# A graph kernel whose initial semaphore increments and one constant are made by GpSimd, not VectorE

## The chip, the cores and the metric

The kernel runs on one core of a Trainium2 chip. The metric is the device time of one execution in microseconds (us), the median of several runs. Before the change it is 3369.89 us, the median of 3 runs (3369.68 to 3379.23).

## The reference

A graph has N = 6250 nodes with 96 features each and E = 206250 edges, sorted by destination. Two layers are computed, each followed by a layer norm:

```python
def mean_agg(x):                       # layer 0
    return segment_sum(x[src], dst) * inv_deg
neigh1 = mean_agg(x); neigh2 = mean_agg(neigh1)
x = layernorm(x + 0.5 * neigh1 + 0.5 * neigh2)

e = concat([x[src], edge_attr])        # layer 1, per edge
messages = gelu(e @ mW1 + mb1) @ mW2 + mb2
gates = sigmoid(gelu(e @ gW1 + gb1) @ gW2 + gb2)
aggregated = segment_sum(messages * gates, dst)
h = x + gelu(concat([x, aggregated]) @ uW1 + ub1) @ uW2 + ub2
x = layernorm(x + layernorm(h) * ln_g + ln_b)
```

## The kernel before, in words

It is written out by hand: every engine has its own program, and semaphores alone order them against each other. There is no planner.

**Prologue.** GpSimd makes two ramps of numbers and an identity matrix, VectorE fills constants and converts the ramps, and the lists of destinations and sources are loaded, turned by TensorE and reduced to keys of tiles.

**First pass (layer 0, first mean).** Edges stand in tiles of 128; 24 tiles make a chunk. For 56 chunks (`NCC`) VectorE compares each tile's keys with a ramp (`ol`, L1476, and `okey`, L1483), which gives two matrices of zeros and ones; TensorE multiplies them (L827) into counts of node pairs in PSUM; ScalarE copies these to SBUF as a slab (L1137), SyncE stores the slab to HBM (L543); and TensorE multiplies the slab before with the nodes' features (L834). `okey` has 6 buffers (`HOTS`), so VectorE can be six tiles ahead of TensorE. A part of the edges is gathered by GpSimd row by row (L693), matched by VectorE (L1420) and multiplied by TensorE (L854, L866). `over_chunks` (L488) writes chunks 0 to 3 out, then a loop whose turn is four chunks (its 12 turns end in 11 taken jumps back), then chunks 52 to 55 out.

**Second pass** loads the slabs back and multiplies them with the first mean; again a loop of four chunks a turn. **Third pass** (layer 1) goes over 202 groups of 8 tiles in a loop whose turn is five groups: GpSimd gathers rows (L733), VectorE adds the edge part (L1804), ScalarE applies gelu. An epilogue updates the nodes.

**Increments.** Many semaphores count how often a buffer has been freed. Since all buffers are free at first, VectorE begins with 26 `sem_inc` instructions (L1269 to L1282) that set these counts, right after its constants (L1256 to L1266).

**Where the loops lie in the programs.** Counting the instructions of each engine's program as the source builds it (marks for jump targets left out, the first instruction is 1), VectorE's loops are: first pass, instructions 257 to 577, a turn of 321; second pass, 903 to 993; third pass, 1302 to 1508. GpSimd's third-pass loop is 645 to 691. SyncE's third-pass loop is 136 to 339, and ScalarE's is 310 to 457. An instruction handled by the engine's sequencer alone (a wait, an increment, register arithmetic, a jump) counts like any other.

Of the kernel before, what the change touches and what calls it, by code (L numbers as in the profile page):

```python
# [58 lines left out]
HOTS = 6  # L59
SLABS = 4  # L60
# [3 lines left out]
GB = CT // GT  # L64
# [23 lines left out]
def bass_gnn(nc, x, src, dst, ea, w_node, w_edge, w_msg2, w_gate2, b_gate2, w_upd1x, w_upd1a, b_upd1,  # L88
# [12 lines left out]
    with ExitStack() as ctx:  # L101
        def sb(name, shape, dt=F32):
            return ctx.enter_context(nc.sbuf_tensor(name, shape, dt))

        def sem(name):
            return ctx.enter_context(nc.semaphore(name))
# [164 lines left out]
        minus_half = sb("minus_half", [P, C])  # L271
# [61 lines left out]
        hot_used = sem("hot_used")  # L333
        key_copied = sem("key_copied")
        evacuated = sem("evacuated")
        slab_stored = [sem(f"slab_stored{k}") for k in range(SLABS)]
# [12 lines left out]
        count1, count2 = CountPass("c1"), CountPass("c2")  # L349
# [13 lines left out]
        wide = WidePairs("w")  # L363
# [13 lines left out]
        gath = Gathered("g")  # L377
# [20 lines left out]
        pass3 = EdgePass("p3")  # L398
# [255 lines left out]
        def _(pool):  # L654
            nc.gpsimd.iota(step_i, pattern=[[-QW, CP]], base=0, channel_multiplier=1).then_inc(s_pool_const, 1)
            nc.gpsimd.iota(iota_i, pattern=[[1, 2 * KB]], base=0, channel_multiplier=0).then_inc(s_pool_const, 1)
            nc.gpsimd.memset(ident[:], 0.0).then_inc(s_pool_const, 1)
            pool.wait_ge(s_pool_const, 3)
            nc.gpsimd.affine_select(out=ident[:], in_=ident[:], compare_op=ALU.not_equal, fill=1.0, base=0,
                                    pattern=[[-1, P]], channel_multiplier=1).then_inc(s_pool_const, 1)  # L660

            def rest_of_x(c):
                pool.wait_ge(split1.top, c + 1)
                if c >= 2:
                    pool.wait_ge(split1.bottom, c - 1)
                nc.gpsimd.tensor_tensor(rests[c % 2][:, :, :], x_of(c), x3_of(c, 0), ALU.subtract).then_inc(split1.rest, 1)
# [586 lines left out]
        @block.vector  # L1253
        def _(dve):

            nc.vector.memset(minus_half[:, :], -0.5)  # L1256
            nc.vector.memset(x3[:, :, :, D:XS], 0.0)
            nc.vector.memset(low[:, NQ * QT:NTP], 0.0)
            nc.vector.memset(key[:, NQ * QT:NTP], 0.0)
# [5 lines left out]
                nc.vector.memset(span_to.rearrange("p (q t) -> p q t", t=QT)[:, :, t], float(b))  # L1265
            nc.vector.memset(ones[:, :], 1.0).then_inc(s_ones, 1)  # L1266
            dve.wait_ge(s_ones, 1)

            for free in (*pass3.row_free, pass3.window_added, pass3.more_added):  # L1269
                dve.sem_inc(free, 1)  # L1270
            dve.sem_inc(hot_used, HOTS)
            dve.sem_inc(evacuated, 2)
            for free in slab_stored:
                dve.sem_inc(free, 16)
            for ps in (count1, count2):
                dve.sem_inc(ps.multiplied, SLABS)
                for free in (ps.collected, ps.placed, ps.added):
                    dve.sem_inc(free, 2)
            dve.sem_inc(wide.added, 1)
            dve.sem_inc(gath.used, GB)  # L1280
            for free in (gath.collected, gath.placed, gath.added):
                dve.sem_inc(free, 1)  # L1282

            step, n = steps(dve, s_pro, 0)

# [650 lines left out]
```

## Time and profile before

| | |
|---|---|
| median of the runs | 3369.89 us |
| the profiled execution, its own time | 3371.44 us |
| its span, from first to last instruction | 3369.6 us |
| TensorE busy | 2450.3 us (73%) |
| VectorE busy | 2086.3 us (62%), 4697 instructions |
| GpSimd busy | 2215.3 us (66%) |
| ScalarE busy | 828.3 us (25%) |
| instruction transfers, queue q14 | 85 packets, 0.70 MB |

PE is TensorE, PEld its loading of weights, DVE is VectorE, ACT is ScalarE, POOL is GpSimd, SP is SyncE. L1476 is line 1476 of the kernel. Waits, increments, register operations and jumps are not counted as busy. "issue" is idle time in which the engine waited for nothing that the profile shows.
### The profile page before, as it was taken

The numbers are of one execution on the slowest core, as the hardware profiler recorded it, in microseconds if no ns is written. First come the engines' busy times: TensorE is split into PE (matmuls) and PEld (weight loads), VectorE is DVE, ScalarE is ACT, GpSimd is POOL, SyncE is SP. The second block draws the span as 40 slices with busy tenths as digits, with TensorE's granted clock in tenths as the row PEclk, the third lists the DMA queues.
The fourth block names the chain that finished last, engine by engine and source line by source line (L and its number), as shares of the span: only waits on it lengthen the run. The fifth ranks groups of instructions, "written<-read, shape, count | busy, mean of one in ns | idle before, by whom it ended". The sixth has DMA issues, their size and how long they took to land. (4 is left out here: it accounts for less than half of the span.)

```text
span 3369.6 us, 64896 instructions
## 1 busy us (share of the span) xinstructions
PE 2450.3 (73%) x15525; PEld 2070.0 (61%) x15526; DVE 2086.3 (62%) x4697; ACT 828.3 (25%) x1135; POOL 2215.3 (66%) x2222
## 2 busy tenths in 40 slices
PE   4998999998999985666666666666666666666665
PEld 3766666676777765555565555555555555555653
DVE  9988988897333345555555555555555555555557
ACT  4444444454000002212112122122121121221211
POOL 5664645520777735777777777777777777777755
PEclk6999999999999987777777777777777777777777
DMA  6443434431887733333333333333333333333321
GB/s 151 154 168 138 163 140 154 145 143 52 316 286 273 271 120 100 94 95 95 94 95 95 94 95 95 94 95 94 95 95 94 95 95 94 95 95 94 95 68 29
DMA packets 215483, 417.02 MB, mean 124 GB/s; under 512 B 81203, under 2 KB 167196, under 8 KB 202062
## 3 DMA queue, kind: packets, MB, share of 16 engines
q0 software_dynamic: 103104, 198.02, 22.7%
q1 hardware_dynamic: 107950, 216.27, 18.4%
q10 hardware_dynamic: 4320, 1.65, 0.2%
q14 instruction: 85, 0.70, 0.1%
q8 instruction: 24, 0.39, 0.1%
HBM read 317.63 MB, written 98.11 MB: 123 GB/s over the span
## 5 line engine op out<-in xcount | busy, mean ns | idle before, releaser
L733 POOL DMA_INDIRECT room<-hidden_table,idx x1572 | 1488.3, 947 | 492.7 <-issue 491.8
L1036 PE MATMUL psum<-w_edge_sb,ea_sb 128*128 128x192 f32 x3232 | 921.9, 466 | 480.2 <-DVE room L1804 478.5
L1036 PEld LDWEIGHTS psum<-w_edge_sb,ea_sb 128*128 128x128 f32 x3232 | 851.9, 288 | 504.1 <-DVE room L1804 487.3
L834 PE MATMUL psum<-x,room 128*128 128x291 bf16 (+1 forms) x5488 | 771.2, 289 | 10.0 <-DVE x L1578 5.8
L693 POOL DMA_INDIRECT room<-x_table,row_index x480 | 525.4, 1094 | 355.6 <-PE psum L854 193.6
L1175 ACT ACTIVATE room<-room 128x768 f32<-128x768 f32 x404 | 336.1, 842 | 1397.7 <-DVE room L1804 1152.8
L834 PEld LDWEIGHTS psum<-x,room 128*128 128x128 f16 x5488 | 537.9, 98 | 171.7 <-DVE x L1578 7.1
L1804 DVE TENSOR_TENSOR room<-room,psum 128x768 f32<-128x768 f32 (+1 forms) x404 | 359.2, 930 | 408.6 <-DMA room<-hidden_table,idx 395.4
L1017 PE MATMUL psum<-ol,room 128*97 128x64 f32 x3224 | 337.7, 261 | 256.4 <-DVE ol L1825 255.9
L1017 PEld LDWEIGHTS psum<-ol,room 128*97 128x97 f32 x3224 | 313.8, 176 | 322.9 <-issue 277.5
L1137 ACT CAST room<-psum 128x784 f16<-128x784 f32 x448 | 362.0, 812 | 393.2 <-PE psum L827 392.3
L1483 DVE TENSOR_SCALAR okey<-iota_key,key_now 128x392 f16<-128x392 f16 (+2 forms) x1344 | 390.8, 351 | 8.1 <-PE psum L827 7.3
L827 PE MATMUL psum<-okey,ol 128*128 128x392 f16 (+2 forms) x2240 | 350.7, 287 | 62.0 <-DVE okey L1483 61.0
L827 PEld LDWEIGHTS psum<-okey,ol 128*128 128x128 f16 x2240 | 202.7, 99 | 142.6 <-DVE okey L1483 43.4
L1476 DVE TENSOR_TENSOR ol<-iota_lo,low_now 128x768 f16<-128x768 f16 x224 | 215.3, 961 | 44.1 <-issue 43.7
L1815 DVE TENSOR_REDUCE gate_dot<-psum 128x8 f32<-128x768 f32 x202 | 193.4, 957 | 7.0
L1811 DVE TENSOR_TENSOR psum<-room,psum 128x768 f32<-128x768 f32 x202 | 193.0, 955 | 0.1
L1755 DVE TENSOR_TENSOR acc<-acc,psum 97x64 f32 x202 | 44.8, 222 | 188.0 <-issue 185.4
L1743 DVE TENSOR_TENSOR psum<-psum,local 128x512 f32<-128x512 f32 x202 | 141.3, 699 | 28.6
L1825 DVE TENSOR_TENSOR ol<-psum,gate 128x512 f32<-128x512 f32 x202 | 139.7, 692 | 21.0
L1450 DVE COPY summed<-psum 128x97 f32<-128x97 f32 (+1 forms) x112 | 28.5, 254 | 191.3 <-PE psum L834 180.7
L1800 DVE TENSOR_TENSOR room<-key,psum 128x192 f32<-128x192 f32 x40 | 14.2, 354 | 197.9 <-DMA key<-hidden_table 197.9
(209 smaller groups left out, 1258.3 us busy)
## 6 DMA issues: line engine op xcount, KB each, us to landing
counts<-room SPq DMA_DIRECT2D x52, 1568.0 KB, 5.6
room<-counts SPq DMA_DIRECT2D x52, 1568.0 KB
key<-hidden_table SPq DMA_DIRECT2D x3000, 0.8 KB
key<-hidden_table ACTq DMA_DIRECT2D x2120, 0.8 KB
ea_sb<-in_ea SPq DMA_DIRECT2D x202, 128.0 KB, 2.5
room<-hidden_table,idx POOLq DMA_INDIRECT x1572
room<-x_table,row_index POOLq DMA_INDIRECT x480
hidden_table<-room SPq DMA_DIRECT2D x7, 672.0 KB, 3.5
```

Of the source, the lines that this page charges most:

```text
L693: pool.indirect_dma_start(row_of(t), None, x3_tables[p], bass.IndirectOffsetOnAxis(ap=row_index[:, at:at + 1].bitcast(U32), axis=0),).then ...
L733: pool.indirect_dma_start(hid[:, k, t, 0:D2], None, hidden_table, bass.IndirectOffsetOnAxis(ap=idx[:, k, t:t + 1].bitcast(U32), axis=0),). ...
L827: mm = nc.tensor.matmul(psum[:, first + b, (a - b * BL) * NT:(e - b * BL) * NT], ol_t, okey_t[:, odd + (a - lo) * NT:odd + (e - lo) * NT], ...
L834: mm = nc.tensor.matmul(psum[0:CW, bank, 0:3 * width], slab[:, t * CW:(t + 1) * CW], x3[:, t, :, 0:width], start=(t == 0), stop=(t == NT - 1))
L1017: mm = nc.tensor.matmul(win_ps, rhs_rows(k, t), hot[:, t, :], start=(t == 0), stop=(t == tiles_of(g) - 1))
L1036: mm = nc.tensor.matmul(pre_ps[h][:, t, :], ea_sb[:, k, h * P:h * P + P], w_edge_sb[:, t, :], start=True, stop=True)
L1137: nc.scalar.copy(slab[:, :, q * QW:(q + 1) * QW].rearrange("p h (b l) -> p h b l", b=2), counted(2 * (q % 2))).then_inc(evacuated, 1)
L1175: nc.scalar.activation(part, part, ACT.Gelu).then_inc(hidden_done, 1)
L1476: nc.vector.tensor_tensor(ol[:, T // OLT, :, :], iota_lo[:, :].unsqueeze(1).to_broadcast([P, OLT, P]), low_now[:, k % 2, T:T + OLT].unsque ...
L1483: nc.vector.tensor_scalar(okey[:, T % HOTS, 0:n_], iota_key[:, from_:from_ + n_], key_now[:, k % 2, T:T + 1], None, ALU.is_equal).then_inc ...
L1804: nc.vector.tensor_tensor(part, part, pre_ps[h][:, t0_:, :], ALU.add).then_inc(pre_added, 1)
L1815: nc.vector.tensor_reduce(gate_dot[:, :], prod_ps, AX_X, ALU.add).then_inc(gate_dotted, 1)
```

## The change

The memset of `minus_half` and all 26 increments move from the head of VectorE's program into the head of GpSimd's: the memset behind GpSimd's own memset of `ident`, the increments behind its affine_select. VectorE's program has 27 instructions fewer ahead of its first loop, GpSimd's has 27 more ahead of its first wait for another engine.

```diff
             nc.gpsimd.memset(ident[:], 0.0).then_inc(s_pool_const, 1)
+            nc.gpsimd.memset(minus_half[:, :], -0.5)
             pool.wait_ge(s_pool_const, 3)
             nc.gpsimd.affine_select(...)
+            for free in (*pass3.row_free, pass3.window_added, pass3.more_added):
+                pool.sem_inc(free, 1)
+            pool.sem_inc(hot_used, HOTS)
+            pool.sem_inc(evacuated, 2)
+            for free in slab_stored:
+                pool.sem_inc(free, 16)
+            for ps in (count1, count2):
+                pool.sem_inc(ps.multiplied, SLABS)
+                for free in (ps.collected, ps.placed, ps.added):
+                    pool.sem_inc(free, 2)
+            pool.sem_inc(wide.added, 1)
+            pool.sem_inc(gath.used, GB)
+            for free in (gath.collected, gath.placed, gath.added):
+                pool.sem_inc(free, 1)
...
         def _(dve):
-            nc.vector.memset(minus_half[:, :], -0.5)
             nc.vector.memset(x3[:, :, :, D:XS], 0.0)
...
             dve.wait_ge(s_ones, 1)
-            (the same 26 increments, as dve.sem_inc)
             step, n = steps(dve, s_pro, 0)
```

## Rows read from the trace of the kernel before

**Rows 1.** Busy time by stage: stretch, its length, engines' busy us, PEclk, DMA share, GB/s

```profile
core 0: us, PE busy (x) PEld busy (x) DVE busy (x) ACT busy (x) POOL busy (x), PEclk, DMA share, GB/s
...
148.00:752.30 604.30, 550.40 (x4293) 408.79 (x4291) 530.72 (x1617) 284.85 (x353) 291.88 (x240) 0.97 0.42 148
...
1333.00:3250.00 1917.00, 1219.33 (x6288) 1130.97 (x6288) 1076.23 (x1614) 382.52 (x591) 1449.58 (x1534) 0.74 0.36 95
```

**Rows 2.** Waits from 148 to 752 us: in total, times, longest, all us

```profile
DVE ol L1476 <- issue: 43.7, 11, 4.1
...
PE psum L827 <- DVE okey L1483: 27.4, 11, 2.6
...
PE psum L866 <- DVE acc L1462: 17.6, 11, 1.7
...
PE psum L854 <- DVE stage L1420: 8.2, 11, 0.8
DVE okey L1483 <- PE psum L827: 6.7, 15, 0.7
```

**Rows 3.** VectorE's timeline across the first loop's first jump back: start, length

```profile
147.58 0.27 DVE L1440 TENSOR_TENSOR acc<-acc,psum 97x112 f32 x1 [0.57 <-issue]
151.74 0.96 DVE L1476 TENSOR_TENSOR ol<-iota_lo,low_now 128x768 f16<-128x768 f16 x1 [3.89 <-issue]
```

**Rows 4.** The same across a jump back of the second pass's loop

```profile
914.89 1.09 DVE L1420 TENSOR_TENSOR stage<-psum,key 128x896 f16<-128x896 f32 x1 [0.41 <-issue]
```

**Rows 5.** DMA queues, 148 to 752 us: packets, MB, share

```profile
q14 instruction: 57, 0.47, 0.3%
```

**Rows 6.** DMA queues, 1385 to 3240 us: all queues that moved anything

```profile
q0 software_dynamic: 71197, 145.92, 30.4%
q1 hardware_dynamic: 60398, 27.92, 5.5%
q10 hardware_dynamic: 4106, 1.56, 0.4%
```

**Rows 7.** Four stretches: 148.3 to 150.2, 155.2 to 156, 162.1 to 163.1, 752.5 to 753.5

```profile
q14 instruction: 2, 0.02, 3.8%
...
q14 instruction: 1, 0.01, 2.4%
...
q14 instruction: 1, 0.01, 2.8%
...
q14 instruction: 1, 0.01, 3.3%
```

**Rows 8.** Single turns of the first pass's loop, from jump to jump

```profile
148.03:202.91 54.88, 49.90 (x393) 37.14 (x391) 48.07 (x147) 25.89 (x32) 28.91 (x24) 0.97 0.43 151
202.91:259.13 56.22, 51.42 (x393) 37.91 (x391) 48.29 (x147) 25.89 (x32) 28.02 (x24) 0.94 0.42 147
...
535.37:589.03 53.66, 48.54 (x393) 36.45 (x391) 47.63 (x147) 25.89 (x32) 29.01 (x24) 1.00 0.44 154
...
259.13:313.91 54.78, 49.68 (x393) 35.77 (x391) 49.61 (x147) 25.98 (x32) 26.64 (x24) 1.00 0.43 151
```

**Rows 9.** Stretches cut where the granted clock changes

```profile
148.03:154.20 6.17, 3.47 (x27) 2.17 (x24) 2.46 (x5) 1.88 (x3) 0.00 (x0) 1.00 0.48 198
154.20:157.60 3.40, 2.92 (x13) 1.92 (x14) 3.40 (x12) 1.37 (x2) 0.00 (x0) 0.51 0.29 120
...
208.80:215.60 6.80, 6.02 (x26) 3.95 (x27) 5.69 (x17) 2.43 (x3) 0.00 (x0) 0.50 0.15 60
```

**Rows 10.** The prologue's timeline, VectorE, ScalarE and GpSimd

```profile
1.29 0.17 DVE L1266 MEMSET ones<- 128x128 f32 x1
...
3.99 0.30 DVE L1288 CAST iota<-room 128x128 f32<-128x128 int32 x1 [2.53 <-issue]
...
5.79 1.00 DVE L1301 CAST local<-room 128x1616 f32<-128x1616 int32 x1
...
18.92 1.41 ACT L1097 CAST x<-x_nm 128x672 bf16<-128x672 f32 x2 [2.57 <-DMA x_nm<-in_x]
...
2.04 0.29 POOL L659 TENSOR_SCALAR_AFFINE_SELECT ident<-ident 128x128 f32<-128x128 f32 x1 [0.17 <-POOL ident L657]
19.76 1.85 POOL L666 TENSOR_TENSOR t<-x_nm,x 128x672 f32<-128x672 f32 x1 [17.43 <-ACT x L1097]
```

**Rows 11.** The load of the destinations: KB, median us from issue to landing

```profile
room<-in_dst SPq DMA_DIRECT2D x1, 808.0 KB, 5.0
```

**Rows 12.** Waits in the third pass, 1382 to 3240 us

```profile
POOL room L733 <- issue: 452.5, 1484, 0.3
...
DVE room L1804 <- DMA room<-hidden_table,idx: 369.6, 129, 3.4
```

More of the change, by code:

```diff
@@ L1267, in _ @@
             dve.wait_ge(s_ones, 1)
[L1269 to L1282, printed above, removed]
             step, n = steps(dve, s_pro, 0)
```

## The prediction

> **What bounds the kernel now.** I first read busy time by stage. The first pass's loop takes 604.3 us, in which TensorE is busy 550.4 us and VectorE 530.7 us [rows 1]: both are nearly full, each feeds the other through six buffers, and GpSimd (291.9 us) and ScalarE have room. The third pass takes 1917 us, with GpSimd busy 1449.6 us [rows 1] and otherwise mostly between its gathers [rows 12]. I looked at the waits of the first loop next, since the change touches VectorE's program ahead of it. The longest wait of VectorE there is for nothing the profile shows: 43.7 us in 11 waits at L1476 [rows 2]. Eleven is the number of taken jumps back of the loop. The timeline shows one of them: VectorE ends L1440 at 147.85 us and starts the next turn at 151.74 us [rows 3]. A jump back in the second pass's loop, with the same kinds of register operations around it, costs 0.41 us [rows 4]. So 3.5 us of each 3.97 us are something special to the first loop.
>
> The view of DMA queues says what. Between 148 and 752 us there are 57 packets of instructions on q14 [rows 5], 0.47 MB, so 8.2 KB each; in the 1855 us of the third pass's steady state, where four engines run loops, there is none at all [rows 6]. Two packets come right at the jump and before VectorE resumes, one 6 us later, one in the next stretch [rows 7], and this repeats: five a turn make 55 of the 57. VectorE's first loop is thus fetched anew in every turn, and VectorE stands still until its first piece is there.
>
> **Why this loop and not the others.** I placed the packets on VectorE's program by its sequencer instructions, each of which has a time in the trace. In straight code and in the loop, a packet comes when VectorE reaches instruction 321, 449 or 577, give or take a few; ScalarE's come at 64, 192, 320 and 448. So a piece is 128 instructions, VectorE's pieces begin at 65, 193, 321, 449, 577 and so on, and reaching one triggers the fetch of the next. At 752.5 us, when the loop is left without a jump, the packet for reaching 577 comes too [rows 7]. The turn of 321 instructions, 257 to 577, therefore touches four pieces (from 193, 321, 449, 577), the last with one instruction, the jump itself, and that one triggers a fifth fetch. The third-pass loop of VectorE, 1302 to 1508, touches three pieces (from 1217, 1345, 1473), triggers a fourth, and never fetches again [rows 6]. Four pieces stay, five do not. I call reach the distance from a loop's first instruction to the last edge of a piece inside it. Reach 320 misses (first pass). Reach 171 (VectorE, third pass) and 201 (SyncE's third-pass loop, 136 to 339 with its edge at 337) hit.
>
> **The change part by part.**
>
> *The shift of VectorE by 27.* The first loop goes to 230 to 550. Its edges are 321 and 449; 577 is outside by 27 instructions. It touches three pieces (from 193, 321, 449) and triggers a fourth, as the third-pass loop does. Reach: 449 - 230 = 219. If this hits, VectorE loses 11 x (3.97 - 0.41) = 39.2 us of standing still [rows 2, 4]. What of it is on the path? TensorE waits at that point for `okey`, 27.4 us in 11 waits, and then 0.75 us each for the gathered matches, 8.2 us [rows 2], which come late since VectorE does. Between its waits TensorE runs without a gap. Freed of the stall, VectorE comes 3.56 us earlier and TensorE 2.5 us, so VectorE is 1.06 us earlier against TensorE, more than the 0.75 us: both waits go, 35.6 us. The 17.6 us at L866 [rows 2] stay: there TensorE needs a sum that VectorE can make only after TensorE has freed buffers. VectorE itself waits for TensorE 6.7 us [rows 2] and gains 39.2 us, so it isn't late next; TensorE is the bound of a turn by a small margin.
>
> *The clock.* The granted clock of turns is 0.97, 0.94 or 1.00 [rows 8], of two levels 1.0 and 0.5, and in the trace each fall comes 5 to 8 us after a jump back, behind the gap in which TensorE stood, and lasts 3.4 or 6.8 us [rows 9]. Turns at 1.00 with gathers took 53.66 and 54.78 us, mean 54.2 [rows 8]; the five at 0.97 took 54.9 in the mean, the three at 0.94 56.1. If all falls vanish, 5 x 0.7 + 3 x 1.9 = 9.2 us more go; if none, nothing. I take 5 us, the middle, because the gap at L866 stays but never had a fall behind it.
>
> *VectorE's prologue.* The 26 increments fill the 2.53 us ahead of L1288 [rows 10], at most 0.1 us each. With them gone, VectorE reaches L1301 some 2 us earlier, but this waits for the destinations, issued at 0.75 us and 5.0 us on the way [rows 11]: they land at 5.75 us, and L1301 starts at 5.79 us [rows 10]. So the wait for the load takes the place of the increments, and the gain is 0 to 0.1 us. ScalarE begins 2 us earlier too, but what it feeds waits for the features until 18.92 us [rows 10].
>
> *GpSimd's additions.* 26 increments at 0.1 us are 2.6 us, the memset 0.1 us. They lie in the 17.43 us in which GpSimd waits ahead of L666 [rows 10], and the first use of a count is after 30 us. Cost 0; without that cover it would be 2.7 us. The memset ahead of affine_select delays the identity by 0.1 us at 2 us; TensorE needs it only behind L1301. GpSimd's later waits and its queue of gathers see nothing of it.
>
> *Other loops.* VectorE's second-pass loop goes to 876 to 966 (reach 85), its third to 1275 to 1481 (reach 198, below SyncE's 201). GpSimd's third goes to 672 to 718, 47 instructions, reach at most 46. All hit by what the rows show: no change.
>
> Sum: 35.6 + 5 = 40.6 us. Against the profiled execution, 3371.4 us, this gives 3330.8 us; that one was 1.5 us above the median of the runs, so I say 3330 us. The bounds of this case are 27.4 us (only the first wait goes) and 35.6 + 9.2 = 44.8 us; in times 3343 and 3325 us.
>
> **The rivals.**
>
> *The loop still misses.* The reach that is held is known only to lie between 201 and 320; I need 219. If what is held moved in steps that put its start between 230 and 257, the stall stays whole: 3370 us. For it: nothing but the gap in the evidence. Against it: the pieces' edges, by which it is 256. On the span of 201 to 320 alone, 18 of 119 speak for it. The Trainium skill, "Runtime: NRT & Kernel Launch", section "Instruction fetch mechanics", says the buffer is two blocks of 256 instructions and that a taken branch out of this window must wait for a fetch. With blocks counted from the program's start the shifted loop, 230 to 550, would touch three of them and still miss, 3370 us, while the old one touched two; the trace's packets of 8.2 KB at every 128 instructions [rows 5] and the miss of the old loop speak against counting so. Chance of this rival 0.10.
>
> *Slower: a loop of the third pass begins to miss.* VectorE's reach there grows from 171 to 198. It decides if less than 198 is held, so if I have SyncE's loop wrong. Then 40 turns pay 3.56 us, 142 us, in a stage where VectorE already waits on gathers that wait on freed rows [rows 12]; part would hide, but with all of it the time is 3371 - 41 + 142 = 3472 us, and with half 3401 us. Against it stands the row without a packet [rows 6]. Chance 0.03. With it I count 0.01 for anything else slower.
>
> *VectorE alone profits.* The stall goes, but TensorE keeps its pace because it is the bound of the turn: only the first wait is given back, 27.4 us, or less if buffers let it slip to a later wait, down to about 20 us: 3344 to 3350 us. For it: TensorE is 91% busy; against: in a turn it stands 4.8 us, of which 3.2 us hang on this stall. Chance 0.08.
>
> **How the numbers follow.** Forecast 0.78, rivals 0.10, 0.04 and 0.08. Faster by over 0.3% (10 us, about what a measurement of this kernel can tell from no change) is 0.86, the same 0.10, slower 0.04. The forecast's 3325 to 3343 us I widen to 3321 to 3347 us for clock and run-to-run spread and to take in half of the third rival; outside are the two first rivals and a little more, some 0.18.
>
> **What would show it right or wrong.** Right: the 43.7 us at L1476 become about 4.5 us; q14 brings about 4 packets instead of 57 between 148 us and the loop's end; TensorE's waits at L827 and L854 are gone, at L866 they stay; turns last about 51.2 us; granted clock in the loop is above 0.97. Clock: if it still falls, the time is 5 us higher. Prologue: L1301 starts at 5.7 to 5.8 us again, now behind a DMA. The prediction is wrong if the packets still come in every turn, or if instruction packets appear after 1385 us.

## The result, and the profile after

The changed kernel takes 3316.66 us, the median of 4 runs (3313.27 to 3317.71); the kernel before took 3371.54 us beside it (3369.68 to 3379.23). The ratio is 0.983, with a 95% interval of 0.981 to 0.985: about 55 us faster, 1.7%. I had said 3330 us and a range of 3321 to 3347 us. The sign and the mechanism came out as forecast, the size did not: the gain is 55 us, not 40.6 us, and the time lies below the range.

The page of the kernel after: the granted clock in 40 slices, instruction transfers, and the line that held the long wait (L1477 is L1476 of before; lines of GpSimd and TensorE have moved by 17).

```profile
PEclk7999999998999986777777777877777777777767
...
q14 instruction: 30, 0.25, 0.0%
...
L1477 DVE TENSOR_TENSOR ol<-iota_lo,low_now 128x768 f16<-128x768 f16 x224 | 215.4, 961 | 4.2 <-PE psum L844 4.1
```

The comparison (`ol`) runs as before, 224 times at 961 ns. Its 43.7 us of "issue" [rows 2] have become 4.1 us behind TensorE, and the program's 85 instruction packets have become 30.

Busy time by stage of after, with the columns of [rows 1]: the first pass's loop from its first jump back to its end, two of its turns, the way from there to the second pass's loop, that loop, and the rest.

```profile
146.17:695.15 548.98, 531.63 (x4293) 400.25 (x4291) 524.64 (x1618) 284.75 (x352) 310.66 (x240) 1.00 0.46 162
146.17:196.40 50.23, 48.54 (x393) 36.29 (x391) 48.00 (x148) 25.89 (x32) 30.84 (x24) 1.00 0.47 164
196.40:246.06 49.66, 48.12 (x393) 36.44 (x392) 47.56 (x148) 25.89 (x32) 31.44 (x24) 1.00 0.48 166
695.15:828.00 132.85, 119.53 (x918) 91.50 (x917) 87.58 (x249) 43.73 (x55) 36.85 (x38) 0.92 0.43 148
828.00:1179.94 351.94, 340.53 (x2755) 275.55 (x2753) 109.97 (x322) 0.00 (x0) 247.24 (x258) 1.00 0.75 261
1179.94:3314.10 2134.16, 1337.61 (x6834) 1220.69 (x6834) 1221.30 (x2151) 427.87 (x642) 1544.44 (x1610) 0.74 0.34 90
```

The same stretches of the kernel before, cut at the same events (the second one's end within 0.4 us):

```profile
148.03:752.25 604.22, 550.32 (x4293) 408.71 (x4291) 530.72 (x1617) 284.85 (x352) 291.88 (x240) 0.97 0.42 148
752.25:882.02 129.77, 116.33 (x912) 89.65 (x910) 87.00 (x248) 43.73 (x55) 34.62 (x36) 0.95 0.43 149
882.02:1236.75 354.73, 341.52 (x2758) 275.58 (x2756) 109.78 (x322) 0.00 (x0) 249.61 (x260) 1.00 0.75 259
1236.75:3369.60 2132.85, 1339.42 (x6834) 1222.72 (x6834) 1220.23 (x2151) 427.68 (x642) 1543.98 (x1610) 0.74 0.34 90
```

Nearly everything lies in one stage. The span is shorter by 55.5 us (3369.6 to 3314.1). The loop gives 604.22 - 548.98 = 55.2 us. Ahead of it are 1.9 us (its first jump comes at 146.17, not 148.03 us). Between the loop and the second pass's loop 3.1 us are given back, where the clock's share is 0.92, not 0.95. The second pass is 2.8 us shorter, the rest 1.3 us longer; the last three nearly cancel (-1.6 us in all). The number that carries the surprise is in the column behind the length: with the same 4293 matmuls TensorE is busy 18.7 us less, 531.63 instead of 550.32 us. The other 36.5 us are time in which it stood (53.9 us before, 17.4 us after).

Waits of after in the loop (total, times, longest, all us):

```profile
PE psum L883 <- DVE acc L1463: 16.7, 11, 1.6
...
DVE acc L1441 <- issue: 6.2, 11, 0.6
...
DVE okey L1484 <- PE psum L844: 4.2, 11, 0.4
DVE ol L1477 <- PE psum L844: 4.1, 11, 0.4
```

Of TensorE's three waits in [rows 2] one is left, L883 (L866 of before), with 16.7 us for its old 17.6 us; those at L844 and L871 (L827 and L854) have no row. The timeline of VectorE across the first jump back answers to [rows 3]:

```profile
146.07 0.27 DVE L1441 TENSOR_TENSOR acc<-acc,psum 97x112 f32 x1 [0.57 <-issue]
146.78 0.96 DVE L1477 TENSOR_TENSOR ol<-iota_lo,low_now 128x768 f16<-128x768 f16 x1 [0.44 <-PE psum L844]
```

The idle time at the jump is 0.44 us, where it was 3.89 us. The DMA queues of after, from 146.2 to 695.1 us, answer to [rows 5]:

```profile
q14 instruction: 2, 0.02, 0.0%
```

From 1330 to 3185 us, the third pass, no queue of instructions appears, as in [rows 6]. The prologue's timeline of after, for [rows 10]:

```profile
1.90 0.23 DVE L1289 CAST iota<-room 128x128 f32<-128x128 int32 x1
...
5.46 1.00 DVE L1302 CAST local<-room 128x1616 f32<-128x1616 int32 x1 [1.62 <-DMA room<-in_dst]
```

The cast that stood behind the increments starts at 1.90 instead of 3.99 us, and 1.62 us of this go into a wait for the destinations.

### The profile page after: what moved, and what is told of

Its sections match the earlier page's. It is cut to its first block and busy times, and to the rows that moved or that the text cites. A ratio compares the mean times of both kernels' runs of the same rounds, so it can differ in the third digit from the quotient of the medians.

```text
span 3314.1 us, 64896 instructions
## 1 busy us (share of the span) xinstructions
PE 2430.4 (73%) x15525; PEld 2059.8 (62%) x15526; DVE 2081.6 (63%) x4696; ACT 828.5 (25%) x1135; POOL 2234.0 (67%) x2223
## 5 line engine op out<-in xcount | busy, mean ns | idle before, releaser
L710 POOL DMA_INDIRECT room<-x_table,row_index x480 | 538.0, 1121 | 284.9 <-issue 157.0
L844 PE MATMUL psum<-okey,ol 128*128 128x392 f16 (+2 forms) x2240 | 342.1, 283 | 34.1 <-DVE okey L1484 33.5
L844 PEld LDWEIGHTS psum<-okey,ol 128*128 128x128 f16 x2240 | 200.0, 98 | 108.5 <-issue 27.1
L1477 DVE TENSOR_TENSOR ol<-iota_lo,low_now 128x768 f16<-128x768 f16 x224 | 215.4, 961 | 4.2 <-PE psum L844 4.1
```

Of the source, the lines that this page charges most:

```text
L710: pool.indirect_dma_start(row_of(t), None, x3_tables[p], bass.IndirectOffsetOnAxis(ap=row_index[:, at:at + 1].bitcast(U32), axis=0),).then ...
L844: mm = nc.tensor.matmul(psum[:, first + b, (a - b * BL) * NT:(e - b * BL) * NT], ol_t, okey_t[:, odd + (a - lo) * NT:odd + (e - lo) * NT], ...
L1477: nc.vector.tensor_tensor(ol[:, T // OLT, :, :], iota_lo[:, :].unsqueeze(1).to_broadcast([P, OLT, P]), low_now[:, k % 2, T:T + OLT].unsque ...
```

## The experiments

All are the changed kernel with one edit, except e9 and e10, which are the kernel before with one edit. The kernel before ran beside each set, at 3371.6 to 3372.8 us. Positions are those of VectorE's first loop in its program, counted as ahead of the prediction.

**e2: 27 small instructions put in front, the increments left with GpSimd (loop 257 to 577).** Is it the place of the loop, or that of the increments?

```diff
             dve.wait_ge(s_ones, 1)
+            for pad in range(27):
+                nc.vector.memset(wide8[:, pad:pad + 1], 0.0)
```

> The same with 27 memsets: the loop lies at 257 to 577, as in the kernel before, but the increments stay with GpSimd. Edge theory: the jump back is the first instruction of a fifth piece's trigger, so every turn is fetched anew: 3371 us, 57 packets in the loop, a wait of 3.9 us in each of 11 turns; the increments' place is worth 0 to 2 us. Distance theory and place of the increments: 3316 us, as with 26.

Measured: 3372.41 us, ratio 1.000 (0.999 to 1.001). The whole gain is gone, with the increments still on GpSimd: their place is worth nothing that shows within the interval, about 3 us, and where VectorE's loop lies is worth all. From 147.3 to 751.4 us, its eleven turns behind the first jump back:

```profile
147.30:751.43 604.13, 551.05 (x4293) 409.81 (x4291) 527.91 (x1618) 284.78 (x352) 292.88 (x240) 0.97 0.41 148
```

```profile
q14 instruction: 57, 0.47, 0.3%
```

**e1: 26 of them (256 to 576).**

> The kernel after, with 26 small memsets added in VectorE's program ahead of its first loop, which then lies at 256 to 576. Edge theory (pieces of 128 instructions, edges at 321, 449, 577; four pieces are held): the loop ends one instruction ahead of the edge at 577, so it still hits: 3316 us, about 2 instruction packets in the loop, no wait of 3.9 us. Rival, distance theory (a jump back over more than some distance misses, wherever the edges are): the turn is 321 long in both kernels, so it can't tell them apart; it must give the time of the kernel after here and in the next run. Rival, place of the increments: the gain came from moving them off VectorE, then 3316 us here and in the next run too.

Measured: 3371.85 us, ratio 1.000 (0.999 to 1.001): it misses, against what I expected. Its waits and its instruction queue from 160 to 690 us, which holds nine jumps back:

```profile
DVE ol L1479 <- issue: 36.2, 9, 4.2
```

```profile
q14 instruction: 49, 0.40, 0.3%
```

The edge that I had placed at 577 is hence at 576 or earlier.

**e5: 25 of them (255 to 575).**

> 25 small memsets: the loop lies at 255 to 575, one instruction earlier than the one with 26, which missed. Edge theory, corrected by the last runs (edges at 320, 448, 576, one earlier than I had placed them): hits, about 3317 us. If the edges lie still earlier, it misses: 3371 us.

Measured: 3316.99 us, ratio 0.984 (0.982 to 0.986), a hit. Waits and queue of the same stretch:

```profile
DVE ol L1479 <- PE psum L844: 3.4, 10, 0.3
```

```profile
q14 instruction: 2, 0.02, 0.0%
```

e1 and e5 differ by one memset that writes one column, and by 3371.85 - 3316.99 = 54.9 us. By this count the edge is exactly at instruction 576.

**e3 and e4: 90 and 91 of them (320 to 640, 321 to 641).** Does a loop farther back miss because it is longer ago that its first instruction was read, or does only the number of pieces count?

> The same with 90 memsets: the loop lies at 320 to 640. Edge theory: its first instruction is the last one of the piece from 193, and it passes the edges at 321, 449 and 577, so it misses in each turn: 3371 to 3375 us. A rival in which only the instruction 577 matters as the place of the jump: 3316 to 3320 us.

> The same with 91 memsets: the loop lies at 321 to 641 and touches three pieces exactly (from 321, 449, 577) and the first instruction of one at 641 would be outside if edges lie at 577 and 705, so 641 is an ordinary place: edges are at 321, 449, 577, 705, hence three pieces, hmm: with edges every 128 the next edge after 577 is 705. Edge theory: hits, 3316 to 3320 us. Rival, a window that slides by single instructions (reach of at most 319): misses with 90 and 91 alike, 3371 us.

Measured: 3318.0 us, ratio 0.984 (0.982 to 0.986), and 3318.61 us, ratio 0.984 (0.983 to 0.986). Both hit; for e3 I had expected a miss, again by the edge placed one too late. A loop later in the program hits as well as one in front of the edge at 576, so being late is no fault in itself, and the sliding window, as stated for e4, which should have missed with both, is out.

**e6: 89 of them (319 to 639).**

> 89 small memsets: the loop lies at 319 to 639, one instruction earlier than the one with 90, which hit. Corrected edge theory: its first instruction is the last one of the piece from 192, so with the edges at 320, 448 and 576 inside it four pieces are touched and a fifth is fetched: misses, 3371 us. Rival, a window that slides by single instructions and holds some 256 to 319 behind the last trigger: hits, 3317 us, as with 90 and 91.

Measured: 3387.94 us, ratio 1.005 (1.003 to 1.006): a miss, and 15 us slower than the kernel before. VectorE's timeline at a jump back shows why:

```profile
205.69 0.27 DVE L1443 TENSOR_TENSOR acc<-acc,psum 97x112 f32 x1 [0.56 <-issue]
211.34 0.96 DVE L1479 TENSOR_TENSOR ol<-iota_lo,low_now 128x768 f16<-128x768 f16 x1 [5.37 <-issue]
```

The stall is 5.37 us, where it was 3.89 us [rows 3]; 11 times 1.4 to 1.5 us are about the 15 to 16 us (in the trace the loop is 14.5 us longer than before, 3.95 us more of it with TensorE busy, the rest with it waiting). The target of the jump is here the last instruction in front of the edge at 320, so the instruction behind it lies in the next piece. That VectorE waits for both pieces fits the packets. In the kernel before, two come between 148.3 and 150.2 us [rows 7]. Here they are apart, one between 206.6 and 207.6 us and one between 208.9 and 210.2 us:

```profile
q14 instruction: 1, 0.01, 1.9%
...
q14 instruction: 1, 0.01, 2.8%
```

VectorE goes on only behind the second, at 211.34 us. Why the second is fetched later here isn't shown. What is measured is that one instruction more or less, e6 against e3, is 70 us. The sliding window of e6's expectation is out as well: 257 instructions from the loop's start to the edge at 576 miss (e6), 256 hit (e3), and 256 are two whole pieces.

**e9 and e10: how much of the change is needed?** Applied to the kernel before, one instruction moved (256 to 576), and two (255 to 575):

```diff
+            nc.gpsimd.memset(minus_half[:, :], -0.5)
...
-            nc.vector.memset(minus_half[:, :], -0.5)
```

```diff
+            pool.sem_inc(evacuated, 2)
...
-            dve.sem_inc(evacuated, 2)
```

> The kernel before with the memset of minus_half alone moved to GpSimd; all increments stay with VectorE. The loop lies at 256 to 576. Edge theory (edge at 576): still misses, 3371 us. If each instruction moved had its share in the gain, 2 us of 55 would come: 3369 us.

> The kernel before with the memset and one increment (evacuated) moved; 25 of 26 increments stay with VectorE. The loop lies at 255 to 575. Edge theory: hits, the whole gain, 3317 us. If the place of the increments mattered, 3367 us or more.

Measured: e9 3374.03 us, ratio 1.000 (0.999 to 1.001); e10 3314.7 us, ratio 0.983 (0.981 to 0.984). Two moved instructions of the 27 bring the whole gain, and 25 increments stay with VectorE at no cost.

**e7 and e8: a pause without a fetch.** The prediction took the clock's falls for 5 us; the profile after shows 18.7 us less TensorE busy time. To see whether the falls come from TensorE's gap or from the fetch, VectorE gets one reduction into scratch columns at the head of each turn, of 22 or 10 rows of the ramp; the loop keeps hitting.

```diff
+                if k == 0 and not isinstance(c, int):
+                    nc.vector.tensor_reduce(wide8[:, 0:22], iota[:, :].unsqueeze(1).to_broadcast([P, 22, P]), AX_X,
+                                            ALU.add)
```

> The kernel after, with one added VectorE instruction of about 3.5 us at the head of each turn of the first loop (a reduction of the ramp into a scratch tile). No instruction is fetched anew (loop at 230 to 551). Theory that the granted clock falls because TensorE stands for about 2.4 us: TensorE's waits and the falls come back, 14 to 19 us for the falls beside 36 us of waits: 3366 to 3371 us, as before the change. Rival, the falls come with the fetch of instructions: the granted clock stays at 1.00 in the loop, and the time is 3350 to 3355 us.

> The same with an added instruction of about 1.6 us. If TensorE feels a delay of VectorE only beyond the 1.1 us that VectorE is ahead, it stands some 0.5 us a turn, and the clock need not fall: 3321 to 3328 us. If every delay of VectorE is paid in full, 3334 us; if it also brings the clock down, 3340 us and over.

Measured: e7 3359.23 us, ratio 0.996 (0.994 to 0.998); e8 3330.07 us, ratio 0.988 (0.986 to 0.989). First e7: the loop's stage and TensorE's waits in it.

```profile
151.90:739.04 587.14, 542.45 (x4293) 405.39 (x4291) 555.96 (x1629) 284.80 (x352) 313.33 (x240) 0.98 0.42 151
```

```profile
PE psum L844 <- DVE okey L1487: 19.3, 11, 1.8
...
PE psum L871 <- DVE stage L1421: 8.5, 11, 0.8
```

Then the same of e8:

```profile
149.50:711.68 562.18, 534.49 (x4293) 399.72 (x4291) 538.82 (x1629) 284.75 (x352) 309.67 (x240) 1.00 0.44 158
```

```profile
PE psum L871 <- DVE stage L1421: 8.5, 11, 0.8
PE psum L844 <- DVE okey L1487: 1.5, 9, 0.2
```

With gaps of 1.75 us at L844 and 0.8 us at L871 (e7) the clock falls in six turns of the loop, and the clock's share is 0.98; turns with a fall take 54.1 us, without one 52.5 us; six falls of 3.4 us at half clock are 6 x 1.7 = 10.2 us, and TensorE is busy 542.45 - 531.63 = 10.8 us more than in the changed kernel. With 0.2 us and 0.8 us (e8) there is no fall at all, and turns are 50.6 to 51.4 us. No instruction is fetched anew in either. So the falls follow TensorE's gap, whatever makes it; that they come with the fetch is refuted. A pause of 3.09 us costs 587.14 - 548.98 = 38.2 us, 3.5 us a turn; one of 1.49 us costs 13.2 us, 1.2 us a turn. Both times lie beside what I expected: e7 is below its 3366 to 3371 us, since the pause was 3.09 and not 3.5 us and the clock fell in six turns and not in eight, and e8 lies between the cases, with a wait at L871 that I hadn't counted and no fall.

**e11: the changed kernel once more, as a neighbour for e12.**

> The kernel after, unchanged, on the chip of the next run: 3317 us.

Measured: 3315.43 us, ratio 0.983 (0.981 to 0.985). The last addition of its first turn, and the loop:

```profile
147.55 0.27 DVE L1441 TENSOR_TENSOR acc<-acc,psum 97x112 f32 x1 [0.57 <-issue]
```

```profile
147.65:695.92 548.27, 530.97 (x4293) 400.46 (x4291) 523.61 (x1618) 284.79 (x352) 311.54 (x240) 1.00 0.46 162
```

The length of the loop, TensorE's busy time and the clock without a fall are those of the profile after again (548.98 and 531.63 us).

**e12: the wait that is left.** With the stall gone, L883 is TensorE's only wait of size in the loop. TensorE issues this multiplication of gathered matches behind tile q == 3 of a chunk, and VectorE's sum isn't there yet. It is issued two tiles later:

```diff
-                    if turn is not None and k == GB and q == 3:
+                    if turn is not None and k == GB and q == 5:
```

> The kernel after, with TensorE's placing of the gathered sum (L883) moved from the fourth to the sixth group of its chunk, so that VectorE's sum has long been added. TensorE's wait of 1.5 us a turn goes. If TensorE bounds the turn, 11 x 1.5 = 17 us: 3300 us. If VectorE is the bound as soon as it goes (it waits for TensorE only 0.8 us a turn, and 0.5 us more ahead of L1463), half of it or less: 3306 to 3312 us.

Measured: 3296.74 us, ratio 0.977 (0.976 to 0.979), 18.7 us below e11 and the fastest kernel of this study. Its loop, cut like the 548.98 us above:

```profile
146.52:677.82 531.30, 529.11 (x4291) 400.19 (x4289) 521.40 (x1618) 284.59 (x353) 309.87 (x241) 1.00 0.47 167
```

TensorE is busy 529.11 of 531.30 us and turns take 47.8 to 48.6 us: the loop is 17.7 us shorter, nearly the 16.7 us that TensorE stood at L883. Its work is now the turn.

## Why the prediction missed the size

**The fetch: right, with the edges one instruction too late.** The stall at L1477 went from 43.7 us to 4.1 us (4.5 forecast), packets in the loop from 57 to 2 (4 forecast), and no loop elsewhere began to miss. The rival of a loop that still misses fell with the first run, that of a third-pass loop with the 1330 to 3185 us that hold no instruction packet. What failed is the fine placing: I gave edges at 321, 449 and 577 "give or take a few", and then used the numbers as exact, for e1 and e3. They are 320 and 576, by e5 against e1 and by e6 against e3. The change itself moved the loop's end to 550, far from both, so this cost the forecast nothing.

"Four pieces stay, five do not" holds in each run: with edges at 320, 448 and 576, a loop that touches three pieces hits (230 to 550, 255 to 575, 320 to 640, 321 to 641), one that touches four misses (256 to 576, 257 to 577, 319 to 639), and all of these have a turn of 321 instructions. But the hits and misses alone don't prove pieces of 128. The Trainium skill, "Runtime: NRT & Kernel Launch", section "Instruction fetch mechanics", has the window as two blocks of 256 instructions. Counted from the start of the program as the source builds it, this is refuted: it would let 257 to 577 (two blocks) hit and 255 to 575 (three) miss, and e2 and e5 measured the reverse, 3372 and 3317 us. With the blocks' edges at 320 and 576 it would give each of the seven results above. For pieces of 128 there speak then the packets, 8.2 KB each, one near instruction 448 too, and five a turn, an odd number, where each block of 256 would bring two; a loop of 447 to 767, which would miss by the one and hit by the other, wasn't tried. So the size of a piece is argued; that the stall is a fetch and hangs on the loop's place is shown. The miss itself is as the same section of the Trainium skill has it, a taken jump out of what is held waits for a fetch, here for 3.5 us beyond a plain jump.

**TensorE's waits: right.** I had 27.4 + 8.2 = 35.6 us of waits gone and L866 unchanged. TensorE stands 36.5 us less, the two waits have no row any more, and 16.7 us stay at L883. So the rival by which VectorE alone profits is out.

**The clock: the term that was mis-sized.** This is the step that failed. I took 5 us, at most 9.2 us; it is 18.7 us. The forecast with it is 35.6 + 18.7 = 54.3 us, and the loop gave 55.2 us. All the rows for it stood ahead of the prediction. The prediction counts five turns at 0.97 with a fall of 3.4 us and three at 0.94 with one of 6.8 us: 5 x 3.4 + 3 x 6.8 = 37.4 us at 1.2 GHz, half of 2.4 GHz. What TensorE does there, it does at half speed, so up to 37.4 / 2 = 18.7 us are lost. The share of the whole stage says it too: 0.03 x 604 us = 18 us. The eight falls cut out exactly give the sum

```profile
sum 37.55, PE 33.82 PEld 21.75 DVE 34.40 ACT 12.32 POOL 0.00; mean PE 4.23 PEld 2.72 DVE 4.30 ACT 1.54 POOL 0.00
```

TensorE works in 33.82 of the 37.55 us, so the half clock by itself takes 16.9 us of the 18.7 us. The other 1.8 us of busy time aren't placed, and it is by chance that half of 37.4 us meets 18.7 us to the tenth. The Trainium skill, "TensorE: Matmul & The Clock Gate", section "Terms", gives the same rule, a penalty of the throttled time by one minus the clock's share; the trace agrees within these 2 us, with 18.7 us less busy time for the same 4293 matmuls. The stretch 208.8 to 215.6 us of [rows 9] and the 6.8 us behind it show what the half clock does. First two matmul lines at half the clock:

```profile
L834 PE MATMUL psum<-x,room 128*128 128x291 bf16 x12 | 3.2, 438 | 0.0
L827 PE MATMUL psum<-okey,ol 128*128 128x392 f16 x4 | 2.1, 533 | 0.0
```

Then at the full clock:

```profile
L834 PE MATMUL psum<-x,room 128*128 128x291 bf16 x32 | 5.0, 294 | 0.0
L827 PE MATMUL psum<-okey,ol 128*128 128x392 f16 x9 | 2.9, 327 | 0.0
```

And all of TensorE's work in the stretch at the full clock:

```profile
215.60:222.40 6.80, 6.80 (x57) 5.22 (x56) 6.33 (x20) 3.19 (x5) 3.37 (x3) 1.00 0.10 23
```

26 matmuls begin in the one [rows 9] and 57 in the other: the stretch is lost by half, not by a tenth. (A single matmul's duration doesn't double, 438 against 294 ns, because its record overlaps the next: 32 x 294 ns = 9.4 us stand in 5.0 us of busy time.) I had instead subtracted turns from turns, 0.7 us and 1.9 us, against a base of 54.2 us, the mean of two turns at 1.00 of which one (54.78 us) was slow for another reason: VectorE was busy 49.61 us in it, 47.63 us in the other, with the same 147 instructions [rows 8]; why isn't shown. The other one [rows 8], 53.66 us, fits: 54.88 - 53.66 = 1.2 us and 56.22 - 53.66 = 2.6 us, so up to 5 x 1.2 + 3 x 2.6 = 14 us even by this way. The turn forecast at 51.2 us is 49.9 us for the same reason. "If none vanish, nothing" was a fair lower end; the upper end was no bound, since it rested on a base of two turns, and the range missed the time by it.

Why they all vanish is shown by e7 and e8: the gap at L866 alone (after) and with 0.8 us at L871 (e8) has no fall behind it, a gap of 1.75 us ahead of that (e7) has six in eleven turns, and one of 2.5 us (before) eight. It isn't the luck of one profile: the other four kernels with the stall have falls in 10 or 11 of the eleven turns (e2's clock is 0.97 above), the other five without stall or pause (e3, e4, e5, e10, e11) have none.

**Prologue, GpSimd: right.** L1302 starts at 5.46 us for a forecast of 5.7 to 5.8 us, behind the DMA, and e2 and e10 put the increments' place at nothing. The first jump back comes 1.9 us earlier, where I gave 0.1 us. 0.33 us are there at L1302, and 1.14 us come at ten matmuls, which TensorE makes at half the clock in the kernel before (2.63 us) and at the full clock in the kernel after (1.49 us), where the clock fell later:

```profile
14.63 2.63 PE L785 MATMUL psum<-room,ones 128*128 128x128 f32 x10 [0.82 <-DVE room L1325]
...
14.30 1.49 PE L802 MATMUL psum<-room,ones 128*128 128x128 f32 x10 [1.31 <-DVE room L1326]
```

The change doesn't make this: e11, the same kernel, comes to the last addition of its first turn at 147.55 us, the kernel before at 147.58 us [rows 3]. So these 1.9 us are luck, not a gain.

**What was given back.** Behind the loop, before the second pass, the clock's share is 0.92 and not 0.95. The stretch is 3.1 us longer, with 3.2 us more of TensorE's busy time: three falls, 20.5 us in all, where before has two, 13.7 us. I had given this stretch no term. It varies between executions of one kernel: in e11 the clock is low for 17.1 us there and the stretch takes 130.78 us, 1.0 us more than before, so no fixed cost of the change is shown.

## What to carry to other kernels

Ahead of any work inside a loop, look for an "issue" wait at its head and for instruction packets in each turn. If both are there, count where the loop lies in its engine's program: here moving two instructions away from in front of it was worth 55 us of 3370 us, one was worth nothing, and putting it one place wrong cost 15 us. Price a bubble of TensorE with what the clock takes behind it, and price that as stretch at half clock by one half, not as a difference of a few turns; and when a wait goes, look at the one that is left (L883, worth another 18.7 us).

## What the runs showed of the hardware that I had not expected

- An edge in a program is sharp to one instruction: 3316.99 us with the loop's last instruction at 575, 3371.85 us at 576.
- A jump to the last instruction in front of an edge stalls VectorE longer, 5.37 us for 3.89 us.
- TensorE's clock makes a gap cost more than its length. The stall of 3.9 us a turn left TensorE waiting 3.2 us of that, and cost 5.0 us a turn; a pause of 3.09 us cost 3.5 us, one of 1.49 us, with no fall behind it, 1.2 us.
